# Probability transposes first in TensorE's step of a tile, and their evacuation first in ScalarE's

**Profiler page.** The page is one execution under the profiler, slowest core; times in us unless marked ns, Lnnn a source line. Parts: engine busy times, 40 slices in busy tenths (PEclk is TensorE's granted clock), DMA queues, the critical chain, the costliest instruction groups (busy, mean ns, idle before and its releaser), DMA issues. The chain is left out here.

```text
span 3400.6 us, 173512 instructions
## 1 busy us (share of the span) xinstructions
PE 3093.2 (91%) x70608; PEld 2351.1 (69%) x70608; DVE 2746.3 (81%) x5562; ACT 2513.6 (74%) x8465; POOL 2168.7 (64%) x2156
## 2 busy tenths in 40 slices
PE   6699998989999889999889999898999988999986
PEld 4477776667777657777657777656777765777763
DVE  4589996689998479999478999668999847999946
ACT  3488887378888358888548888737888836888842
POOL 1477775667776467777466777467777656777643
PEclk9799999999999999999899999999999999999987
DMA  2022221022222112222102222102222211222200
GB/s 69 10 58 63 57 60 52 27 56 64 56 60 61 37 38 65 56 60 60 56 17 62 60 57 63 48 27 64 56 62 58 58 35 46 56 62 58 59 26 25
DMA packets 109804, 175.40 MB, mean 52 GB/s; under 512 B 26160, under 2 KB 32432, under 8 KB 108848
## 3 DMA queue, kind: packets, MB, share of 16 engines
q1 hardware_dynamic: 109616, 172.88, 18.7%
HBM read 19.69 MB, written 2.10 MB: 6 GB/s over the span
## 5 line engine op out<-in xcount | busy, mean ns | idle before, releaser
L437 POOL TENSOR_TENSOR rt<-rt,tmp 128x512 f32<-128x512 f32 x768 | 971.5, 1286 | 181.4 <-DVE tmp L1035 181.3
L443 POOL TENSOR_TENSOR rt<-rt,rn 128x512 f32<-128x512 f32 x768 | 777.1, 1043 | 342.0 <-DVE rn L1065 309.5
L858 ACT ACTIVATE pr<-ps,mx 128x64 f32<-128x64 f32 x3072 | 927.5, 371 | 4.7 <-DVE mx L1071 4.3
L858 ACT ACTIVATION_READ_ACCUMULATOR pr<-ps,mx 128x1 f32 x3072 | 795.0, 266 | 0.0
L1034 DVE TENSOR_TENSOR rt<-pu,tab 128x512 f32<-128x512 f32 x768 | 526.5, 686 | 108.6 <-ACT sq L849 89.9
L600 PE MATMUL pu<-w_hi,x_lo 128*128 128x512 f32 x1152 | 534.6, 464 | 55.2 <-DVE tmp L1035 33.8
L849 ACT ACTIVATE sq<-pu 128x512 f32<-128x512 f32 x768 | 448.7, 626 | 162.3 <-PE pu L602 143.5
L1035 DVE TENSOR_TENSOR tmp<-pu,tab 128x512 f32<-128x512 f32 x768 | 522.4, 680 | 0.0
L1042 DVE TENSOR_REDUCE ss<-sq 128x16 f32<-128x1024 f32 x384 | 465.8, 1213 | 5.2
L602 PE MATMUL pu<-w_hi,x_hi 128*128 128x512 f32 x1152 | 466.1, 405 | 0.2 <-issue 0.2
L601 PE MATMUL pu<-w_lo,x_hi 128*128 128x512 f32 x1152 | 462.8, 402 | 0.0
(11 more groups left out here) (150 smaller groups left out, 5893.8 us busy)
## 6 DMA issues: line engine op xcount, KB each, us to landing
vw<-v SPq DMA_DIRECT2D x768, 64.0 KB, 2.0
vw<-v SPq DMA_DIRECT2D x384, 128.0 KB, 2.4
vwx<-v SPq DMA_DIRECT2D x384, 128.0 KB, 2.4
w_in<-wqkv SPq DMA_DIRECT2D x6, 1536.0 KB, 6.1
wo_s<-wo SPq DMA_DIRECT2D x6, 512.0 KB, 7.0
out<-x SPq DMA_DIRECT2D x8, 256.0 KB, 2.3
w_s<-w SPq DMA_DIRECT2D x6, 341.0 KB, 3.1
w_s<-w SPq DMA_DIRECT2D x6, 192.0 KB, 2.9
```

The lines of the kernel that those rows point to most:

```text
L437: pool.tensor_tensor(r, r, tmp[:, c, :], ALU.add).then_inc(rope_done, 1)
L443: pool.tensor_tensor(r, r, per_head(rn[:, j % 2, c, :]), ALU.mult).then_inc(norm_done, 1)
L858: e = act.activation(pr[:, j % 2, c, par, :], ps[:, par, c * SLOTS:(c + 1) * SLOTS], ACT.Exp, bias=mx[:, j % 2, par, c:c + 1], accum_out=r ...
```

**Timings so far.**

| | us |
|---|---|
| median of 3 runs | 3398.45 (3396.95 to 3401.77) |
| the profiled execution's own time | 3402.39 |
| its span in the trace | 3400.6 |
| PE (TensorE matmul) busy | 3093.2 (91%) |
| DVE (VectorE) busy | 2746.3 (81%) |
| ACT (ScalarE) busy | 2513.6 (74%) |
| POOL (GpSimd) busy | 2168.7 (64%) |
| PE, DVE, ACT busy from 1300 to 1560 us (attention, 260 us) | 253.57, 242.97, 230.87 |

**Task.**

```python
for i in range(DEPTH):                       # 6 layers
    x = attn_layer(shift_tokens(x), ...) + x
    x = ffn_layer(shift_tokens(x), ...) + x

def attn_layer(x, Wqkv, qs, ksc, Wo):
    q, k, v = split(x @ Wqkv)                # 16 heads of 64
    q, k = l2norm(q) * qs, l2norm(k) * ksc
    q, k = rotary(q), rotary(k)
    # each window of 32 queries sees itself and the 32 keys before
    sim = where(mask, -max, einsum(q, k2) * 8.0)
    out = einsum(softmax(sim), v2)
    return out @ Wo
```

**Patch.** In each step TensorE issues the transposes of tile t-3's probabilities ahead of mask and scores of tile t-2, in place of after the transposes of tile t-4's outputs. ScalarE evacuates the transposed probabilities ahead of the transposed outputs. No operation is added or removed, and no semaphore wait is altered; each goes with its operation.

```diff
 # TensorE, attention_step
+                if has[3]:
+                    turn_probabilities(at[3], t - 3, part)
                 if has[2]:
                     score(at[2], t - 2, part, start, LOW)
                 if has[4]:
                     turn_output(t - 4, has[2])
-                if has[3]:
-                    turn_probabilities(at[3], t - 3, part)
                 if has[2]:
                     score(at[2], t - 2, part, start, HIGH)
 # ScalarE, attention_step
+                if has[3]:
+                    act.wait_ge(pt_done, t - 2)
+                    act.activation(pT[...], halves_of(px), ACT.Copy).then_inc(pt_evac, 1)
                 if has[4]:
                     act.wait_ge(ot_done, t - 3)
                     act.activation(oT[...], halves_of(pt), ACT.Copy).then_inc(ot_evac, 1)
-                if has[3]:
-                    act.wait_ge(pt_done, t - 2)
-                    act.activation(pT[...], halves_of(px), ACT.Copy).then_inc(pt_evac, 1)
                 if has[0]:
                     square(j, t, part, (0, 1))
```

More of the change, by code:

```diff
@@ L872, in attention_step @@
                 at = [(j - d) % NT for d in range(5)]
+                if has[3]:
+                    act.wait_ge(pt_done, t - 2)
+                    act.activation(pT[:, :, :].rearrange("p i (a t) -> p i a t", t=HALF), halves_of(px), ACT.Copy)\
+                        .then_inc(pt_evac, 1)
                 if has[4]:
@@ L876, in attention_step @@
                         .then_inc(ot_evac, 1)
-                if has[3]:
-                    act.wait_ge(pt_done, t - 2)
-                    act.activation(pT[:, :, :].rearrange("p i (a t) -> p i a t", t=HALF), halves_of(px), ACT.Copy)\
-                        .then_inc(pt_evac, 1)
                 if has[0]:
```

**Predicted.** The attention loop was taken as bound by a ring of TensorE and ScalarE, going over VectorE after the change. A likeliest loss of 0.13 us over 168 loop steps made 22 us, giving 3420 us, range 3396 to 3440.

**Effect.** Run time stayed within half a per cent, up by 0.5%.

The changed kernel takes 3419.36 us (median of 13 runs, 3412.35 to 3423.62), the kernel before, timed beside it, 3402.19 us (13 runs, 3387.84 to 3410.31). The ratio is 1.005, with a 95% interval from 1.0038 to 1.0063: some 17 us slower. The profiled execution took 3422.04 us, with a span of 3420.2 us.

A forecast was written before the change was run, and what follows sets the result against it.

The forecast's parts named there:

- Direction and time: Whole kernel: slower, 3420 us within 3396 to 3440, with chance 0.66 for slower by over 0.2%.
- The normalisation now opens TensorE's step: Attention loop, step opening: moved transposes wait for VectorE's normalisation, which reads px; a step grows 0.08 to 0.2 us.
- The work between step opening and the first projection is the same in sum: TensorE's step in the loop: reordered work takes equally long, so it ends later only by what the opening loses.
- Fill and drain add little: Outside the steady loop: fill and drain hardly change the loss of 13 to 34 us; no separate size given.
- ScalarE's new order shortens nothing in the ring: ScalarE's evacuations in the loop: the new order fills ScalarE's own idle time and wins nothing in the ring.
- The ring: Attention loop, 13.30 us a step: TensorE and ScalarE before; then over VectorE, 8.37 and 4.93 us plus 0.06 to 0.1.
- The rival: Loop: VectorE's normalisation moves forward, TensorE wins half of 0.28 us, about 3375 us; chance 0.14 for faster by over 0.2%.

**Why the prediction was right in its time and wrong in its sum.**

The main cause: a step of the steady loop takes 13.49 us where it took 13.22, which is 42 us over the 156 steady intervals. 0.16 us of it come from TensorE's step now waiting at its head for VectorE's normalisation, 0.12 from two groups of transposes that no longer stand back to back. With the change in the loop alone the kernel takes 1.32% more (3445.04 us against 3399.47). The change as a whole costs only 0.5% (3419.36 us against 3402.19), as its order in the pipeline's drain is a gain: made there alone, it takes the kernel from 3403.78 to 3361.46 us.

- **Direction and time: right.** Forecast were 3420 us and a range of 3396 to 3440; measured were 3419.36. The closeness is luck. A loss twice as large as forecast met a gain that wasn't forecast.
- **"The normalisation now opens TensorE's step": right, and shown.** The transposes write `px`, which VectorE's normalisation still reads; they start 0.10 us behind its end in step after step. TensorE used to wait for the queries at this place, 0.33 us on average; it now waits 0.50. With nothing moved, and only the first matmul of the step (the mask) made to wait for the normalisation as its last wait, a step grew from 13.22 to 13.39 us. The forecast had 0.08 to 0.2, likeliest 0.13, and this part measured 0.16.
- **"The work between step opening and the first projection is the same in sum": the failed step.** It is the same in instructions, not in time. From the first matmul of its step to the first projection of the next tile TensorE took 3.30 us before and takes 3.41 now. The transposes of outputs and of probabilities were issued back to back: 0.55 us from the start of the first group to that of the second, 0.59 from there to the next work. Apart, each group took 0.64. With the mask put first again, so that nothing waited for VectorE, but the groups left apart, this stretch stayed at 3.41 us and the step at 13.34. That is 0.12 us a step, 18 us in all, which the sum didn't have. Both parts make 0.28 us, near the 0.27 measured.
- **"Fill and drain add little": the other failed step.** The drain took 23.4 us less and the stretch from it to the next layer's attention 7.7 less. About half of the drain's gain, 11.8 us, is a wait that went: before, TensorE stood still for 2.2 to 2.5 us in the last drain step of each of the first five layers, amid the 128 matmuls that apply the probabilities. The order itself gives less: with the change in the drain alone the output projection of the second layer's last tile started 4.52 us behind the normalisation, where it started 4.83 us behind it before. With ScalarE's old order under TensorE's new one it was 5.12 us, the wait was back, and the drain took 247.4 us instead of 220.0.
- **"ScalarE's new order shortens nothing in the ring": right for the loop, where it was argued.** With ScalarE's old order the steps stayed at 13.50 us. But "fill and drain add little" carried it over to the whole kernel, and there ScalarE's order is worth about 42 us (3461.46 us against 3419.36, timed apart; as ratios to before, 1.0168 against 1.005).
- **The ring,** from VectorE's first rotation of a step to its normalisation, then over TensorE and ScalarE's squares to the next rotation, was drawn too simply. Between the first rotation and the normalisation VectorE still waits 0.19 us for the second pair of squares, so the first rotation has slack: with ScalarE's old order it came 0.15 us later, and the step didn't grow. The 13.30 us from one rotation to the next were also a single reading; from the starts of the normalisations at the same two boundaries it is 13.22, which is the mean.
- **The rival,** that VectorE moves its normalisation forward and TensorE wins half of its gap, found no support: the run from first rotation to the end of the normalisation was 8.34 us before and 8.37 after.

The wait in the drain was a late transfer of code. The totals of the waits amid the application are 27.4 to 29.0 us (19 times) in every kernel whose drain had ScalarE's old order and 15.0 to 16.2 us (14 times) in every one with the new. It isn't TensorE's code by itself: with ScalarE's order alone put back, TensorE's instructions were those of the changed kernel, and the wait was there (2.19 us). The trace lists the DMA packets of an instruction queue, 119 of 16,384 bytes in each kernel. With ScalarE's old order the packet in question started when TensorE had begun 93 or 94 of the 128 matmuls (23 steps of 25), and TensorE went on 2.3 to 3.0 us behind its start; with the new order it started during the output projection ahead of them (15 of 15), and there was no such wait. The Trainium skill says, on the page "Runtime: NRT & Kernel Launch", in the section "Instruction fetch mechanics", that a sequencer fetches its code in blocks of 16 KiB by a DMA queue of its own, mostly hidden. The size of the packets agrees; hidden it was in one order and not in the other. Why ScalarE's order moves the start of the transfer stays open.

The granted clock may hold another part of the gain. It was 1.00 in five of the six drains of the fastest variant, where before it was 0.77 to 0.98; how much that gives wasn't separated. The 7.7 us behind the drain weren't traced either; the clock there was 0.91 to 0.96 before and 0.93 to 0.97 after.

**What to carry to other kernels.**

An operation put at the head of an engine's step makes all of its own waits the step's opening: look for who last reads the buffer that it writes, not only for who makes what it reads. Groups of small matmuls that stand back to back are not free to part; read the price from the distances of their starts. And split a timing into loop, fill and drain before believing it: here one reordering lost 42 us in the loop and gained 23 in the drain, and the kernel with it in the drain only was the fastest (3361.46 us). A wait that nothing in the list of semaphores explains is to be held against the packets of the instruction queue: half of the drain's gain was such a wait.

**What the runs showed of the hardware.**

- The place of a wait in its row counts. With the wait for the normalisation as the first of three ahead of the mask, the mask came 0.25 us behind the end of the normalisation in the step shown (0.31 in the mean of seven); with the same wait last it came 0.15 us behind. The steps were 13.54 and 13.39 us.
- Of two groups of 16 transposes of 64x64 in 32-bit floats, back to back, the first held TensorE for 0.55 us and the second for 0.59; with mask or scores between the groups, each held it for 0.64, at a granted clock of 1.00.
- In the last drain step of the first five layers TensorE stood still for 1.8 to 2.8 us inside a run of 128 small matmuls that wait for nothing, in all five kernels with ScalarE's old order there, and in none of the three with the new. Each time a 16,384-byte packet of the instruction queue had started 2.3 to 3.0 us before TensorE went on.
